# Weighting the second expert's rows on VectorE, tile by tile, instead of on ScalarE

**Profiler page.** The page is one execution under the profiler, slowest core; times in us unless marked ns, Lnnn a source line. Parts: engine busy times, 40 slices in busy tenths (PEclk is TensorE's granted clock), DMA queues, the critical chain, the costliest instruction groups (busy, mean ns, idle before and its releaser), DMA issues. The chain is left out here.

```text
span 546.1 us, 12541 instructions
## 1 busy us (share of the span) xinstructions
PE 389.6 (71%) x3866; PEld 327.6 (60%) x3866; DVE 391.3 (72%) x881; ACT 278.5 (51%) x709; POOL 176.3 (32%) x213
## 2 busy tenths in 40 slices
PE   2255899546799999999999698600038999999500
PEld 1154787435699999999988588500026677767300
DVE  3999966699688888888847749699704555555366
ACT  0798059546555555555500098640026677667343
POOL 4146026550000000000000105777715788655500
PEclk9998579866699999999999855555568999999855
DMA  6911000038677765755684021225225666767199
GB/s 206 375 61 31 1 2 0 6 77 188 123 122 101 144 115 128 123 122 121 102 236 155 9 90 61 98 100 181 100 58 119 128 144 138 149 130 133 50 368 346
DMA packets 145863, 67.46 MB, mean 124 GB/s; under 512 B 122682, under 2 KB 138752, under 8 KB 145676
## 3 DMA queue, kind: packets, MB, share of 16 engines
q1 hardware_dynamic: 136012, 52.53, 41.2%
q0 software_dynamic: 5760, 14.14, 7.9%
q10 hardware_dynamic: 4032, 0.03, 0.5%
HBM read 21.18 MB, written 18.76 MB: 73 GB/s over the span
## 5 line engine op out<-in xcount | busy, mean ns | idle before, releaser
L1395 PE MATMUL bank<-arena 128*128 128x256 f16 x1250 | 150.3, 274 | 2.3 <-DMA arena<-arena 2.3
L764 ACT ACTIVATE arena<-bank 128x400 f16<-128x400 f32 x200 | 88.2, 507 | 83.1 <-PE bank L1413 75.6
L1395 PEld LDWEIGHTS bank<-arena 128*128 128x128 f16 x1250 | 118.7, 98 | 15.8 <-issue 2.5
L1508 PE MATMUL bank<-arena 128*128 128x128 f16 x672 | 61.6, 229 | 37.0 <-DMA arena<-dispatched_rows 34.2
L1078 DVE SCALAR_TENSOR_TENSOR X<-bank,rsdown,X 128x256 f32<-128x256 f32 x125 | 58.1, 480 | 31.9 <-PE bank L1395 31.9
L1508 PEld LDWEIGHTS bank<-arena 128*128 x672 | 49.1, 100 | 49.3 <-issue 39.4
L694 POOL DMA_INDIRECT expert_rows<-arena x56 | 56.9, 1017 | 44.2 <-DVE arena L1284 33.8
L1413 PE MATMUL bank<-second,arena 128*128 128x100 f16 x800 | 57.8, 223 | 16.7 <-DVE second L1069 12.6
L1275 DVE SCALAR_TENSOR_TENSOR arena<-arena 128x256 f16<-128x256 f32 x56 | 27.6, 494 | 56.5 <-ACT arena L851 54.4
L1413 PEld LDWEIGHTS bank<-second,arena 128*128 128x128 f16 x800 | 49.9, 106 | 22.0 <-ACT arena L764 11.1
L685 POOL DMA_INDIRECT dispatched_rows<-arena x50 | 51.6, 1031 | 34.8 <-DVE arena L1122 20.1
(11 more groups left out here) (277 smaller groups left out, 536.2 us busy)
## 6 DMA issues: line engine op xcount, KB each, us to landing
arena<-expert_rows SPq DMA_DIRECT2D x5, 1280.0 KB, 12.2
arena<-in_L_ffn_w SPq DMA_DIRECT2D x16, 256.0 KB, 6.3
second<-in_L_ffn_w SPq DMA_DIRECT2D x16, 256.0 KB, 3.9
X<-in_x SPq DMA_DIRECT2D x4, 768.0 KB
out<-X SPq DMA_DIRECT2D x4, 640.0 KB
dispatched_rows<-arena SPq DMA_DIRECT2D x9, 130.0 KB
arena<-in_L_ffn_b SPq DMA_DIRECT2D x1, 1024.0 KB, 5.3
arena<-dispatched_rows SPq DMA_TRANSPOSE x56, 3.6
```

The lines of the kernel that those rows point to most:

```text
L764: act.activation(CNT[:, t % 2, :].rearrange("p (a d) -> p a d", a=NT)[:, :, g * SD:(g + 1) * SD], bank[g % CB][:, 0:NT * SD].rearrange("p ...
L1395: last = mm(half_slot(n), AT[:, d % (2 * BT), c * BT + q, :], H[:, s, d, :], start=(j == 0 and s == 0), stop=(j == BT - 1 and s == 1))
L1508: last = mm(bank[j % HB][:, f * P:(f + 1) * P], wparts[:, bass.ds(expert[j], 1), 0, sw, k * D + f * P:k * D + (f + 1) * P].rearrange("p e ...
```

**Starting point.**

- median of 3 runs: 547.46 us (545.98 to 547.85)
- the profiled execution: 547.85 us, span 546.1 us
- busy: TensorE, VectorE, ScalarE, GpSimd: 71%, 72%, 51%, 32%
- last fused and last wide operation on VectorE: start at 538.41 and 540.57 us

**Reference program.**

```python
def _moe(tokens, router_w, w1, b1, w2, b2):
    logits = tokens @ router_w.T
    probs = softmax(logits)
    rw, re = top_k(probs, 2)
    rw = rw / rw.sum(-1, keepdims=True)
    combine = zeros((N, 8)).at[arange(N)[:, None], re].set(rw)
    out = tokens
    for e in range(8):
        h = gelu(tokens @ w1[e] + b1[e], approximate=False)
        y = h @ w2[e] + b2[e]
        out = out + combine[:, e:e + 1] * y
    return out

x = x + graph_layer(layernorm(x), W, src, dst)
x = x + _moe(layernorm(x), ...)
```

**Patch.** ScalarE's loop over plane 1 and its semaphore go away. VectorE does two fused operations per tile, one for each plane. The second waits for the first's end through `link`, as both write the same tile of `X`; the wait for the residual is now per tile.

```diff
@@ in ScalarE's program
-            for c in range(NB):
-                act.wait_ge(s_planes[c], 16)
-                for t in range(c * BT, (c + 1) * BT):
-                    act.activation(yplanes[:, t, 1, :], yplanes[:, t, 1, :], ACT.Copy,
-                                   scale=cw[:, t, 1:2]).then_inc(s_second, 1)
@@ in VectorE's program
             for c in range(NB):
                 dve.wait_ge(s_planes[c], 16)
-                at = slice(c * BT, (c + 1) * BT)
-                dve.wait_ge(s_xup, (c + 1) * BT)
-                for t in range(c * BT, (c + 1) * BT):
-                    last = dve.scalar_tensor_tensor(X[:, t, :], yplanes[:, t, 0, :], cw[:, t, 0:1], X[:, t, :],
-                                                    ALU.mult, ALU.add)
-                link(last)
-                dve.wait_ge(s_second, (c + 1) * BT)
-                dve.tensor_tensor(X[:, at, :], X[:, at, :], yplanes[:, at, 1, :], ALU.add).then_inc(s_fin, BT)
+                for q in range(BT):
+                    t = c * BT + q
+                    dve.wait_ge(s_xup, t + 1)
+                    link(dve.scalar_tensor_tensor(X[:, t, :], yplanes[:, t, 0, :], cw[:, t, 0:1], X[:, t, :],
+                                                  ALU.mult, ALU.add))
+                    dve.scalar_tensor_tensor(X[:, t, :], yplanes[:, t, 1, :], cw[:, t, 1:2], X[:, t, :],
+                                             ALU.mult, ALU.add).then_inc(s_fin, 1)
```

More of the change, by code:

```diff
@@ L388, in gnn_moe @@
         s_planes = [sem(f"expert_rows_loaded_{c}") for c in range(NB)]
-        s_second = sem("second_expert_rows_weighted")
         s_fin = sem("outputs_ready")
```

**Estimate beforehand.** The prediction took VectorE to bound the last 29 us: 547.46 us before, plus 6.0 us for VectorE's later end, minus 0.5 us of store backlog, gave 553.0 us, range 550.9 to 554.6 us.

**After the run.** The edit cost 0.8% of the run time.

The changed kernel takes 551.46 us (median, 550.61 to 552.36), the kernel before beside it 547.03 us (545.98 to 547.85): 4.43 us more, a ratio of 1.008 with a 95% interval of 1.0062 to 1.0098.

The account below looks back on a forecast made before the run.

Parts of the forecast that it names:

- VectorE as the bound: Last stage: VectorE sets the pace at 4.85 us per changed chunk, waiting for no load after the first chunk.
- ScalarE's work off the path: Last stage: ScalarE's weighting runs beside VectorE, so removing it saves work that costs nothing.
- The lost overlap: Within each tile on VectorE: waiting for the first fused operation's end forbids the 0.08 us overlap with the second.
- The hand-over: Between a tile's two fused operations on VectorE: 0.09 us added after the awaited end, making a tile 0.97 us.
- The store backlog: After VectorE's end: stores spread wider leave no backlog on the transfer engines, which may give back 0.5 us.
- The way to no change: VectorE's fused operations keep 0.40 us pace despite waits: about 548.2 us with store backlog given back; chance within 0.3%: 0.04.
- starting point: Whole kernel before the change: 547.46 us, to which the forecast added its terms.

**Why the prediction of a slowdown held, and where its terms were off.**

**The main cause.** The last stage is VectorE's: it waits for no other engine and no load from the second chunk on in the changed kernel, from the third on before, and the stores follow it. The change gives it 25 more fused operations in place of five wide additions, and a wait for an unfinished operation in every tile; a chunk of five tiles went from 3.56 to 4.58 us. Its stretch from the first load's landing to its end grew from 18.36 to 22.99 us, by 4.63 us, and the time grew by 4.43 us, from 547.03 to 551.46 us. Two kernels between the two split the 4.63 us, by one profile of each:

| step from kernel to kernel | VectorE's stretch | adds |
|---|---|---|
| before: per chunk five fused operations, one wait, one addition over 1280 columns | 18.36 us | |
| the addition cut in five over 256 columns | 19.21 us | 0.85 us |
| the additions as fused operations on unweighted rows, ScalarE's part gone, one wait per chunk | 20.51 us | 1.30 us |
| the changed kernel: a wait within each tile, five per chunk | 22.99 us | 2.48 us |

So a little over half of the loss is the 20 waits more: each tile's second operation stands right behind the first and waits for its end. The rest is more instructions and a dearer kind. Per later chunk these three steps are 0.21, 0.32 and 0.49 us, 5.1 us for five; 0.47 us of it took the place of waits in the first two chunks before, for the second load and for ScalarE. The times of the kernels between are coarser: from 547.12 us they rise to 547.23 and 549.09 us, by 0.1 us (-0.3 to 1.3) where the stretch grew by 0.85 us, and by 2.0 us in all where it grew by 2.15 us.

**VectorE as the bound.** The prediction took it that VectorE, not the loads or ScalarE, sets the pace, and that it would wait for no load after the first chunk. The trace after shows one wait for a load in the stage, the first. With ScalarE's work put back beside the changed code, VectorE not waiting for it, the stretch stayed at 22.99 us and the time was 551.78 us, so the two engines do not slow each other. The prediction also put ScalarE's work off the path; before the change VectorE waited for it 0.17 us in each of the first two chunks, of which about 0.1 us in all counted. Its removal brought no more than that.

**The lost overlap.** The prediction said that the wait within a tile forbids the 0.08 us overlap of neighbouring operations. That was right: in the changed kernel starts stand 0.51 us apart across such a wait and 0.40 us apart elsewhere. With the operations interleaved, so that each wait is met when it is reached, all starts are 0.40 us apart, the stretch is 19.88 us and the time 548.98 us. That kernel keeps all 25 waits (and those for the residual); so it is the unfinished operation that costs, not the instruction that waits.

The Trainium skill, page "VectorE: DVE Perf Modes", section "The DRAIN you can't avoid", reports eight copies that take the same time with a semaphore after each as with one at the end. Here, on fused operations of 0.48 us, the measurement differs and decides: with an independent operation put ahead of each of the 25 waits the stretch is 3.11 us shorter.

**The hand-over, mis-sized.** The prediction added 0.09 us of hand-over after each end waited for, taken from the gap ahead of the addition over 1280 columns. Ahead of an operation over 256 columns it is 0.03 us: in the changed kernel's profile one ends at 523.17 + 0.48 = 523.65 us, and the next starts at 523.68 us. This made a tile 0.97 instead of 0.92 us and the stretch 24.3 instead of 22.99 us, so that 6.0 us were forecast where 4.63 came. It is the wide instruction that starts later, not the number of waits ahead of it: with the wide addition cut in five behind the same two waits the gap is 533.33 - (531.24 + 2.06) = 0.03 us too.

**The store backlog, a term that came to nothing.** The prediction gave back 0.5 us because stores spread wider would leave no backlog of transfers at VectorE's end. The backlog did go (transfer share just after VectorE's end 1.01 before, 0.33 after), but 4.04 us pass from VectorE's end to the end of the span in both. In the changed kernel no bytes move in the first 0.94 us behind VectorE's end (transfer share 0.00 from 546.16 to 547.10 us), and in both the bytes of the last stores are through about 1 us before the span's end. So earlier stores filled a time in which the last ones had not begun. That the tail is set by the issuing of the last three stores and the landing of the last is a reading of the two traces; no kernel tried it. The two misses, 1.4 us too much and 0.5 us given back for nothing, had opposite signs and partly cancelled, which was luck. It was 553.0 us, 1.5 us high; 0.4 us of this is its starting point, 547.46 us where the kernel before took 547.03 us beside the changed one, and 0.2 us that the times differ by 4.43 us and the stretches by 4.63 us.

**The way to no change.** The rival that came nearest to no change needed the fused operations to keep their 0.40 us pace in spite of the waits, with a stretch of about 20 us. That pace exists, but only with each wait's operation finished in time, in the interleaved kernel; and even that kernel is slower than before, by 0.33% (0.24% to 0.43%), because 25 more fused operations cost more than five wide additions: the stretch is 19.88 us against 18.36 us.

**What to carry to other kernels.**

Where one engine sets the pace, one wide instruction on work prepared by an idle engine can beat several narrow fused ones, as it did here: the fused form saved ScalarE 10.5 us of work, of which about 0.1 us had been waited for. Where an operation needs the result of the one before, put an independent one between them; that took 3.1 us off the stretch and 2.5 us off the time (551.46 to 548.98 us) for 25 pairs and changed no arithmetic. When a chain is costed, take the distance between starts, once for neighbours that wait and once for neighbours that do not, and take the gap from instructions of the same width.

**What the runs showed of the hardware that was not expected.**

- On float32 tiles of 128 x 256 in on-chip memory a fused multiply-add (one scalar per row, two tensors) lasts 480 ns and in a row costs 0.40 us; a plain addition of two tensors lasts 419 ns and in a row costs 0.34 us. The fused form costs 0.06 us more for the same columns.
- The plain addition lasts 419 ns over 256 columns and 1.49 us over 1280. The Trainium skill, page "VectorE: DVE Perf Modes", section "The TRN2 errata", gives (N + 151) / 0.96 ns for a float32 addition over N columns, which would be 424 ns and 1.49 us as an estimate; the traces agree.
- An instruction over 1280 columns started 0.09 us after the end that it waited for, one over 256 columns 0.03 us after. Why the wide one starts later was not looked into.
- Transfers at full share for the first 1.4 us behind VectorE's end did not move the end of the span: 4.04 us passed with them (share 1.01) and without them (0.33).
